# Two gated cross-attention layers on eight cores: the first attention's output product, and the row work behind it, one step later

## The chip, the cores and the metric

One Trainium2 chip, all eight of its cores; each core runs the same program on its own rotation of the batches, and nothing is exchanged between cores. The time is device microseconds (us) of the slowest core. TensorE multiplies matrices into PSUM, VectorE, ScalarE and GpSimd work on elements, and SyncE starts transfers. In the profile they are PE (with PEld for its weight loads), DVE, ACT, POOL and SP. Each engine takes its instructions in the order in which the program wrote them; a wait on a semaphore stands in that order too.

## The reference, cut to what matters

Two layers of cross-attention with gates, each followed by a feed-forward part, on 32 batches of 100 rows by 256:

```python
x = x + tanh(g_xattn[0]) * attn0(layernorm(x), ctx, ...)   # 16 heads, causal, padding mask, softmax
x = x + tanh(g_ffn[0]) * ffn0(layernorm(x), ...)           # scaled by maxima over ALL 32 batches
x = x + tanh(g_xattn[1]) * attn1(layernorm(x), ctx, ...)
x = x + tanh(g_ffn[1]) * ffn1(layernorm(x), ...)
```

The first feed-forward part scales by a maximum over all batches, so every core computes the first attention for all 32 batches; what follows is done for a core's own four.

## The kernel before, in words

The change touches one function, `stage_attn0` (lines 155 to 1131), the first attention. It writes the order of each engine out by hand as one loop per engine, `for t in range(B + 2)` with B = 32 (PE at line 651, ACT 807, DVE 999, POOL 1106, SP 453). One pass of that loop is called a step here. Step t works on three batches at once: it makes the probabilities of batch t and the scores of batch t+1 (`main`, `ahead`), turns and multiplies out batch t-1 (`tail`), and finishes the rows of batch t-2 (`behind`).

The score part of a batch runs in two halves of eight heads. PE writes plain scores into `b_S` (`scores`, line 563); DVE takes each row's maximum and writes its negative in two parts (`greatest`, 948, with lines 952, 957 and 959); PE turns that (`turn_minus`, 578, line 583, out `b_ST`); ACT places it beside the queries (`place_minus`, 760, line 764); PE writes the scores a second time, transposed and shifted by it (`shifted`, 587), and ACT takes the exponentials (`exps`, 769, line 773). `b_S` holds one half: the next `scores` waits for the maxima of the last.

The tail of a batch: PE multiplies the probabilities with the values (`weighted_v`, 597, line 605), ACT copies the result (818), PE transposes it (`turn_o`, 610), DVE divides by the sums (1023 and 1025, giving `b_on`), PE transposes that (`turn_rows` of `on`, 620), ACT rounds it to a high part (833, `b_onT_high`) and DVE subtracts to a low part (1044, `b_onT_low`), and PE makes the output product (`out_product`, 627). All of these results lie in one PSUM bank, `b_M`. The row work behind it: DVE adds the gated product to x (1005) and takes mean and variance (1009, 1011, 1013), POOL the inverse root (1110, 1112), ACT normalises (825, `b_xn`), PE transposes (`turn_rows` of `xn`), ACT copies the result out of `b_M` (`turned_rows`, 776, line 780, `xnT`), DVE takes the rows' largest magnitude (1036), and SP stores the copy (413).

Two waits keep `b_M` in order. `turn_o(t-1)` waits until line 1005 has read the last product (line 612). DVE's line 1044 in step t waits for the high part and, at line 1043, for a count of copies of line 780:

```python
dve.wait_ge(onT_ready, t)
wait_from_one(dve, xnT_ready, min(t - 1, B - 2))
dve.tensor_tensor(onT[1][:, :, :], M_[:, 0:C * T].rearrange("p (c n) -> p c n", c=C), onT[0][:, :, :],
                  ALU.subtract).then_inc(onT_low, 1)
```

That count reaches t-1 with the copy of batch t-2.

Between these stand pieces of other work, dealt out by `between(t, quarter, do)` (295): up to step 23 one projection after each half of scores, for batches to come, in a cycle of four steps. With t mod 4 = 2 the two pieces transpose rows of x (here "x-step"), with 3 they are the query projections ("q-step"), with 0 the key projections ("k-step"), with 1 the value projections ("v-step"). Each piece has a part on PE, one on ACT, one on DVE and some on POOL and SP, at the same quarter of each engine's step. In a v-step the second piece on ACT begins with four normalisations of rows to come (line 721). From step 24 on the pieces are transposes of weights and projections for the second attention, up to three a step. POOL also quantises weights (`quantise_weights`, 133).

Of the kernel before, what the change touches and what calls it, by code (L numbers as in the profile page):

```python
# [18 lines left out]
ALU = mybir.AluOpType  # L19
# [135 lines left out]
def stage_attn0(nc, ap, dram, keep, w4, ffw, w_gate, xnT, x_first, c_first, c_parts):  # L155
# [24 lines left out]
    with ExitStack() as ctx:  # L180
# [139 lines left out]
        with nc.Block() as block:  # L320
# [165 lines left out]
            def _(pe):  # L486
# [164 lines left out]
                for t in range(B + 2):  # L651
                    main, ahead, tail, behind = t < B, t < B - 1, 0 < t <= B, t > 1
                    if tail:
                        weighted_v(t - 1, 0)
                        weighted_v(t - 1, 1)
                    if t == B:
                        piece(NPIECES - 2)
                    if main:
                        turn_minus(t, 1)
                        shifted(t, 0)  # L660
                        shifted(t, 1)
                    if ahead:
                        scores(t + 1, 0)
                    between(t, 0, piece)
                    between(t, 1, piece)
                    if tail:
                        turn_o(t - 1)
                    if t == B:
                        piece(NPIECES - 1)
                    if t == 0:  # L670
                        stream_ones(nc, M_[0:T, 0:4 * T], keep["ones_ident"], 4)
                    if main:
                        shifted(t, 2)
                        shifted(t, 3)
                    between(t, 2, piece)
                    if tail:

                        pe.wait_ge(on_ready, t)
                    if behind and t != B:
                        turn_rows(xn, xn_ready, t - 2, C * T, xnT_mm)  # L680
                    if tail:
                        turn_rows(on, on_ready, t - 1, 0, onT_mm)
                    if ahead:
                        turn_minus(t + 1, 0)
                        scores(t + 1, 1)
                    between(t, 3, piece)
                    if t == B:
                        stream_ones(nc, SC[:, 0, 0:4 * T], keep["ones_ident"], 6)
                    if tail:
                        out_product(t - 1)  # L690
                    if t == B:
                        stream_ones(nc, SC[:, 0, 0:4 * T], keep["ones_ident"], 2)
                        pe.wait_ge(x1_ready, B)
                        turn_rows(xn, xn_ready, t - 2, C * T, xnT_mm)
                        stream_ones(nc, SC[:, 0, 0:4 * T], keep["ones_ident"], 6)
                    if t == 0:
                        pe.wait_ge(line_here, 2 * 16)
                        nc.tensor.matmul(M_[0:H, 0:LINE], rel, onehot, start=True, stop=True).then_inc(line_mm, 1)
# [3 lines left out]
            def _(act):  # L702
# [73 lines left out]
                def turned_rows(n):  # L776
# [3 lines left out]
                    nc.scalar.copy(xnT[v][:, :, :], M_[:, C * T:2 * C * T].rearrange("p (c n) -> p c n", c=C))\  # L780
                        .then_inc(xnT_ready, 1)

                def weight_high(w):
                    act.wait_ge(w_here[w], 16)
                    nc.scalar.activation(keep[w][0], raw[w], ACT.Copy, scale=DK ** -0.5 if w == "wq" else 1.0)\
                        .then_inc(w_round, 1)
# [20 lines left out]
                for t in range(B + 2):  # L807
                    main, ahead, tail, behind = t < B, t < B - 1, 0 < t <= B, t > 1
                    if main:
                        place_minus(t, 1)  # L810
                        exps(t, 0)
                        exps(t, 1)
                    if t == B:
                        piece(NPIECES - 2)
                    between(t, 0, piece)
                    if tail:
                        act.wait_ge(pv_mm, 2 * t)
                        nc.scalar.copy(o_sb[:, :], OP[:, 0:4 * T]).then_inc(o_ready, 1)
                    between(t, 1, piece)
                    if t == B + 1:  # L820
                        turned_rows(t - 3)
                    if behind:
                        act.wait_ge(rstd_ready, t - 1)
                        wait_from_one(act, xnT_mm, t - 2)
                        nc.scalar.activation(xn[:, :], x1[(t - 2) % SLOTS][:, :], ACT.Identity, bias=off[:, 0:1],
                                             scale=rstd[:, 0:1]).then_inc(xn_ready, 1)
                    if main:
                        exps(t, 2)
                        exps(t, 3)
                    between(t, 2, piece)  # L830
                    if tail:
                        act.wait_ge(onT_mm, t)
                        nc.scalar.copy(onT[0][:, :, :], M_[:, 0:C * T].rearrange("p (c n) -> p c n", c=C))\
                            .then_inc(onT_ready, 1)
                    if behind and t != B:
                        turned_rows(t - 2)
                    if ahead:
                        place_minus(t + 1, 0)
                    between(t, 3, piece)
                    if t == 0:  # L840
                        act.wait_ge(line_mm, 1)
                        nc.scalar.copy(keep["line"][:, :], M_[0:H, 0:LINE]).then_inc(line_ready, 1)
                    if t == B - 2:

                        act.wait_ge(turned, sum(BY_ACT(n) for n in range(NPIECES)))
                        nc.scalar.copy(w_gate[0][:, :], ffw["w_gate"][:, :]).then_inc(w_high, 1)
            @block.vector
            def _(dve):
# [149 lines left out]
                oT = M_[0:T, :].rearrange("p (h d) -> p h d", d=32)  # L998
                for t in range(B + 2):
                    main, ahead, tail, behind = t < B, t < B - 1, 0 < t <= B, t > 1  # L1000
                    if behind:
                        v = (t - 2) % SLOTS
                        dve.wait_ge(y_mm, t - 1)
                        dve.wait_ge(xb_ready, t - 1)
                        dve.scalar_tensor_tensor(out=x1[v][:, :], in0=M_[0:T, 0:D], scalar=keep["gates"][0:T, 0:1],
                                                 in1=xb[v][:, :], op0=ALU.mult, op1=ALU.add).then_inc(x1_ready, 1)
                        dve.wait_ge(x1_ready, t - 1)
                        wait_from_one(dve, xn_ready, t - 2)
                        dve.bn_stats(st[:, :], x1[v][:, :]).then_inc(stats, 1)
                        dve.wait_ge(stats, t - 1)  # L1010
                        dve.bn_aggr(mv[:, :], st[:, :]).then_inc(aggr, 1)
                        dve.wait_ge(aggr, t - 1)
                        dve.tensor_scalar(ve[:, :], mv[:, 1:2], EPS, None, ALU.add).then_inc(var_eps, 1)  # L1013
                    if ahead:
                        greatest(t + 1, 0)

                    several = 2 * t >= W_FIRST - AHEAD
                    between(t, 0, whole)
                    if several:
# [11 lines left out]
                        between(t, 1, piece)  # L1031
                    if not several:
                        between(t, 1, next_rows)
                    if behind:
                        dve.wait_ge(xn_ready, t - 1)
                        dve.tensor_reduce(keep["absmax"][0:T, t - 2:t - 1], xn[:, :], AX_X, ALU.max,
                                          apply_absolute_value=True).then_inc(absmax, 1)
                    if t == B:
                        piece(NPIECES - 1)
                    between(t, 2, whole)  # L1040
# [4 lines left out]
                                          ALU.subtract).then_inc(onT_low, 1)  # L1045
                    if ahead:
                        greatest(t + 1, 1)
                    between(t, 3, whole)
                    if t in W_SCALES:
                        dve.wait_ge(w_loaded[W_SCALES.index(t)], 16)  # L1050
# [7 lines left out]
            def _(pool):  # L1058
# [45 lines left out]
                for j in range(AHEAD):  # L1104
                    piece(j)
                for t in range(B + 2):
                    if t > 1:
                        pool.wait_ge(var_eps, t - 1)
                        wait_from_one(pool, xn_ready, t - 2)
                        pool.tensor_tensor(rstd[:, :], ve[:, :], keep["neg_half"][0:T, 0:1], ALU.pow).then_inc(pow1, 1)  # L1110
                        pool.wait_ge(pow1, t - 1)
                        pool.tensor_scalar(off[:, :], mv[:, 0:1], rstd[:, 0:1], -1.0, ALU.mult, ALU.mult)\
                            .then_inc(rstd_ready, 1)
                    if t < B:
                        wait_from_one(pool, x_loaded[t // G % XSLOTS], 16 * ((t // G + XSLOTS - 1) // XSLOTS))
                        if t == 0:
# [8 lines left out]
                        piece(NPIECES - 1)  # L1125
                    for half in range(2):
                        between(t, 2 * half, piece)
                        between(t, 2 * half + 1, piece)
                        if half == 0:
                            for k in range(min(W_STEPS, w_done(t)), min(W_STEPS, w_done(t + 1))):  # L1130
                                quantise_weights(pool, w4, k, w_scaled, w_chain)
# [1009 lines left out]
```

## Time and profile before

| what | us |
|---|---|
| three runs, median (lowest to highest) | 633.09 (632.44 to 633.21) |
| the profiled execution's own time | 633.0 |
| its span on the slowest core, core 7 | 631.2 |
| spans of all cores | 624.0 to 631.2 |
| PE busy / DVE busy / ACT busy / POOL busy in the span | 499.2 / 459.9 / 412.0 / 182.2 |

The span runs from the first to the last instruction of the slowest core; the run's own time is 1.8 us longer. A busy share is a mean over stages with different limits: the loop of the first attention fills about the first 330 us, then come the feed-forward part and the part for a core's own batches. In a timeline a row gives start and duration of a group of instructions; matmuls are pipelined, so the next one starts before the last has ended, and distances between starts tell more than durations.

### The profile page before, as it was taken

The numbers are of one execution on the slowest core, as the hardware profiler recorded it, in microseconds if no ns is written. First come the engines' busy times: TensorE is split into PE (matmuls) and PEld (weight loads), VectorE is DVE, ScalarE is ACT, GpSimd is POOL, SyncE is SP. The second block draws the span as 40 slices with busy tenths as digits, with TensorE's granted clock in tenths as the row PEclk, the third lists the DMA queues.
The fourth block names the chain that finished last, engine by engine and source line by source line (L and its number), as shares of the span: only waits on it lengthen the run. The fifth ranks groups of instructions, "written<-read, shape, count | busy, mean of one in ns | idle before, by whom it ended". The sixth has DMA issues, their size and how long they took to land. (4 is left out here: it accounts for less than half of the span.)

```text
span 631.2 us, 13528 instructions; the slowest of 8 cores (624.0 to 631.2 us)
## 1 busy us (share of the span) xinstructions
PE 499.2 (79%) x4915; PEld 427.2 (68%) x4915; DVE 459.9 (73%) x1045; ACT 412.0 (65%) x714; POOL 182.2 (29%) x231
## 2 busy tenths in 40 slices
PE   2759998989999999889996999998820018898884
PEld 2646887778888888767764999997720018476662
DVE  3626698998888887657664586399998975767962
ACT  3334877777878878776661475389995965366560
POOL 2311426668586766311211000300000002602000
PEclk9886999999999999999999899999985558768996
DMA  5799787877676757641624400000033026674000
GB/s 132 156 183 191 179 190 194 201 167 162 145 154 145 158 123 156 145 79 35 152 64 109 151 1 0 26 19 0 2 84 92 0 41 114 131 144 91 9 9 13
DMA packets 48109, 65.44 MB, mean 104 GB/s; under 512 B 15494, under 2 KB 44523, under 8 KB 46091
## 3 DMA queue, kind: packets, MB, share of 16 engines
q1 hardware_dynamic: 46555, 63.29, 45.3%
q10 hardware_dynamic: 1488, 1.29, 0.8%
q8 instruction: 40, 0.66, 0.5%
q14 instruction: 26, 0.21, 0.2%
HBM read 46.57 MB, written 17.95 MB: 102 GB/s over the span
## 5 line engine op out<-in xcount | busy, mean ns | idle before, releaser
L952 DVE TENSOR_REDUCE b_S<-b_S 100x8 f32<-100x800 f32 x64 | 63.7, 995 | 25.1 <-PE b_S L556 25.1
L764 ACT CAST b_qs<-b_ST 16x400 bf16<-16x400 f32 x128 | 56.0, 483 | 39.3 <-PE b_ST L583 38.5
L773 ACT ACTIVATE b_p<-b_ST 100x400 f32<-100x400 f32 x128 | 57.3, 500 | 5.3 <-PE b_ST L556 4.6
L73 PE MATMUL c_P<-up,late 128*128 128x400 f32 x288 | 54.8, 347 | 6.6 <-ACT up L1247 6.6
L73 PEld LDWEIGHTS c_P<-up,late 128*128 128x128 f32 x288 | 51.8, 188 | 9.4 <-ACT up L1247 9.3
L73 PE MATMUL c_P<-up,w_gate_high 128*128 128x400 f32 x192 | 51.8, 351 | 1.1 <-DVE up L1329 1.1
L1110 POOL TENSOR_TENSOR b_rstd<-b_ve,neg_half 100x1 f32<-100x1 f32 x32 | 17.8, 557 | 110.5 <-DVE b_ve L1013 110.5
L556 PEld LDWEIGHTS b_S<-b_ks,b_qs 96*100 96x100 bf16 x512 | 43.0, 128 | 6.2
L553 PE MATMUL b_S<-b_pad_rhs,ones_ident 101*100 101x400 bf16 x128 | 43.7, 341 | 4.0 <-issue 4.0
L556 PEld LDWEIGHTS b_ST<-b_qs,b_ks 112*100 112x100 bf16 x512 | 42.5, 127 | 6.0
L556 PE MATMUL b_S<-b_ks,b_qs 96*100 96x100 bf16 x512 | 45.4, 211 | 0.0
L556 PE MATMUL b_ST<-b_qs,b_ks 112*100 112x100 bf16 x512 | 44.9, 210 | 0.0
L553 PE MATMUL b_ST<-causal_rhs,b_pad_lhs 101*100 101x400 bf16 x128 | 43.3, 338 | 0.0
L86 PE MATMUL c_P<-ident,part 128*128 128x128 f32 x5 | 1.8, 393 | 52.4 <-DVE part L1422 32.8
L1903 DVE CUSTOM_DVE_ANT_0 h_biased<-h_S,late 100x361 f32<-100x361 f32 x64 | 32.4, 528 | 12.1 <-PE h_S L1615 11.9
L1995 POOL TENSOR_TENSOR h_rstd<-h_ve,neg_half 100x1 f32<-100x1 f32 x4 | 2.6, 646 | 127.3 <-DVE h_ve L117 127.3
L73 PEld LDWEIGHTS c_P<-up,w_gate_high 128*128 128x128 f32 x192 | 36.5, 193 | 1.7 <-DVE up L1329 1.7
L86 PEld LDWEIGHTS c_P<-ident,part 128*128 128x128 f32 x5 | 0.7, 171 | 53.5 <-DVE part L1422 33.2
L1247 ACT ACTIVATE gate<-c_P,scale 128x800 f32<-128x800 f32 x24 | 22.3, 929 | 22.1 <-PE c_P L73 22.1
L73 PE MATMUL c_P<-up,w_gate_low 128*128 128x400 f32 x96 | 33.6, 350 | 0.0
L1833 ACT ACTIVATE h_p<-h_p 121x600 f32<-121x600 f32 x24 | 16.9, 704 | 22.7 <-DVE h_p L1922 22.5
L605 PE MATMUL b_O<-b_p,b_va 100*17 100x100 f32 x1024 | 28.2, 250 | 0.0
(343 smaller groups left out, 1600.5 us busy)
## 6 DMA issues: line engine op xcount, KB each, us to landing
b_qs<-scratch_q SPq DMA_DIRECT2D x16, 400.0 KB, 7.9
scratch_k<-b_kp SPq DMA_DIRECT2D x8, 600.0 KB, 5.3
b_ks<-scratch_k SPq DMA_DIRECT2D x8, 600.0 KB, 7.4
scratch_q<-b_qp SPq DMA_DIRECT2D x7, 600.0 KB, 3.7
b_ks<-scratch_k SPq DMA_DIRECT2D x8, 400.0 KB, 8.6
b_qs<-scratch_q SPq DMA_DIRECT2D x16, 200.0 KB, 5.2
scratch_xn1T<-xnT SPq DMA_DIRECT2D x28, 100.0 KB
up<-scratch_xn1T SPq DMA_DIRECT2D x7, 400.0 KB, 6.5
```

Of the source, the lines that this page charges most:

```text
L73: last = nc.tensor.matmul(out, left[a](c), right[b](c), start=(n == 0), stop=(n == len(terms) - 1))
L553: nc.tensor.matmul(out[0:T, 0:4 * T], lhs, rhs[:, :, :].rearrange("p a n -> p (a n)"), start=True, stop=False, skip_group_check=True)
L556: last = nc.tensor.matmul(out[0:T, j * T:(j + 1) * T], left(heads + j), right(heads + j), start=False, stop=True, skip_group_check=True)
L605: last = nc.tensor.matmul(OP[r:r + DV, g * T:(g + 1) * T], va[t // G % VSLOTS][0:T, t % G, head, :], p[2 * h + j // QUARTER][:, j % QUARTE ...
L764: nc.scalar.copy(qs[t // G % 2][STACK:ROWS, HALF * h + 4 * b:HALF * h + 4 * b + 4, t % G * T:(t % G + 1) * T], ST[(4 * t + 2 * h) % len(ST ...
L773: nc.scalar.activation(p[r][:, :, :].rearrange("p j n -> p (j n)"), ST[n % len(ST)][0:T, 0:4 * T], ACT.Exp).then_inc(p_ready, 1)
L952: dve.tensor_reduce(top.rearrange("p (a j) -> p a j", a=2), SC[:, :, 0:4 * T].rearrange("p a (j n) -> p a j n", n=T), AX_X, ALU.max)\
L1110: pool.tensor_tensor(rstd[:, :], ve[:, :], keep["neg_half"][0:T, 0:1], ALU.pow).then_inc(pow1, 1)
L1247: nc.scalar.activation((gate, up)[phase][:, m:m + 2, cols(group(phase, t))], P_[:, j % BANKS:j % BANKS + 2, 0:GT], ACT.Abs if phase and t ...
L1833: nc.scalar.activation(p[i % NP][:, :, :], p[i % NP][:, :, :], ACT.Exp).then_inc(p_ready, 1)
L1903: dve.tensor_tensor_reduce(biased[j % 2][:, :], SC[j % 2][:, 0:S], bias[0:T, HALF * h + j, 0:S], 1.0, -3.0e38, ALU.add, ALU.max, top[h][:, ...
L1995: pool.tensor_tensor(rstd0[:, :], ve0[:, :], keep["neg_half"][0:T, 0:1], ALU.pow).then_inc(rstd0_ready, 1)
```

## The change

In steps 2 to 31 the output product of batch t-2 moves from the end of step t-1 into step t, behind the first half of scores of batch t+1. On DVE lines 1005 to 1013 move behind the first `greatest`, and line 1036 moves behind the second. POOL's inverse root moves behind the addition of x and the first quarter's piece. ACT's normalisation moves behind the rounding of `onT`, and its copy of the transposed rows to the end of the step; PE's transposes of these rows move to the end of the step too. The lines of SP are as before. Lines 1041 to 1044 are as before.

```diff
@@ tensor engine @@
                     if ahead:
                         scores(t + 1, 0)
+                    if behind and t <= B:
+                        out_product(t - 2)
                     between(t, 0, piece)
                     between(t, 1, piece)
...
                         pe.wait_ge(on_ready, t)
-                    if behind and t != B:
+                    if t > B:
                         turn_rows(xn, xn_ready, t - 2, C * T, xnT_mm)
                     if tail:
                         turn_rows(on, on_ready, t - 1, 0, onT_mm)
...
                     between(t, 3, piece)
+                    if behind and t < B:
+                        turn_rows(xn, xn_ready, t - 2, C * T, xnT_mm)
                     if t == B:
                         stream_ones(nc, SC[:, 0, 0:4 * T], keep["ones_ident"], 6)
-                    if tail:
                         out_product(t - 1)
@@ scalar engine @@
+                def normalise_rows(t):
+                    act.wait_ge(rstd_ready, t - 1)
+                    wait_from_one(act, xnT_mm, t - 2)
+                    nc.scalar.activation(xn[:, :], x1[(t - 2) % SLOTS][:, :], ACT.Identity, bias=off[:, 0:1],
+                                         scale=rstd[:, 0:1]).then_inc(xn_ready, 1)
...
-                    if behind:
-                        act.wait_ge(rstd_ready, t - 1)
-                        wait_from_one(act, xnT_mm, t - 2)
-                        nc.scalar.activation(xn[:, :], x1[(t - 2) % SLOTS][:, :], ACT.Identity, bias=off[:, 0:1],
-                                             scale=rstd[:, 0:1]).then_inc(xn_ready, 1)
+                    if t >= B:
+                        normalise_rows(t)
                     if main:
                         exps(t, 2)
                         exps(t, 3)
...
-                    if behind and t != B:
+                    if behind and t < B:
+                        normalise_rows(t)
+                    if t > B:
                         turned_rows(t - 2)
                     if ahead:
                         place_minus(t + 1, 0)
                     between(t, 3, piece)
+                    if behind and t < B:
+                        turned_rows(t - 2)
@@ vector engine @@
+                    if ahead:
+                        greatest(t + 1, 0)
                     if behind:
                         v = (t - 2) % SLOTS
                         dve.wait_ge(y_mm, t - 1)
...
-                    if ahead:
-                        greatest(t + 1, 0)
-
...
-                    if behind:
-                        dve.wait_ge(xn_ready, t - 1)
-                        dve.tensor_reduce(keep["absmax"][0:T, t - 2:t - 1], xn[:, :], AX_X, ALU.max,
-                                          apply_absolute_value=True).then_inc(absmax, 1)
...
                     if ahead:
                         greatest(t + 1, 1)
+                    if behind:
+                        dve.wait_ge(xn_ready, t - 1)
+                        dve.tensor_reduce(keep["absmax"][0:T, t - 2:t - 1], xn[:, :], AX_X, ALU.max,
+                                          apply_absolute_value=True).then_inc(absmax, 1)
@@ gpsimd @@
-                    if t > 1:
-                        pool.wait_ge(var_eps, t - 1)
-                        wait_from_one(pool, xn_ready, t - 2)
-                        pool.tensor_tensor(rstd[:, :], ve[:, :], keep["neg_half"][0:T, 0:1], ALU.pow).then_inc(pow1, 1)
...
                         between(t, 2 * half, piece)
+                        if half == 0 and t > 1:
+                            pool.wait_ge(var_eps, t - 1)
+                            wait_from_one(pool, xn_ready, t - 2)
+                            pool.tensor_tensor(rstd[:, :], ve[:, :], keep["neg_half"][0:T, 0:1], ALU.pow).then_inc(pow1, 1)
...
                         between(t, 2 * half + 1, piece)
```

## Rows read from the trace of the kernel before

**Rows 1.** Busy time by window: window, its length, PE, PEld, DVE, ACT, POOL, clock, DMA.

```profile
173.42:205.99 32.57, 31.12 (x410) 27.38 (x409) 27.36 (x75) 26.48 (x61) 23.91 (x28) 1.00 0.70 154
```

**Rows 2.** What PE waited for, 71.84 to 328 us: total, times, longest.

```profile
PE b_M L86 <- DVE b_on L1025: 7.9, 9, 1.4
```

**Rows 3.** Timeline of PE through step 15, a q-step: start, duration.

```profile
180.75 0.88 PE L605 MATMUL b_O<-b_p,b_va 100*17 100x100 f32 x32
181.56 0.25 PE L583 MATMUL b_ST<-ones_ident,b_minus 100*112 100x100 bf16 x1
...
182.37 0.34 PE L553 MATMUL b_S<-b_pad_rhs,ones_ident 101*100 101x400 bf16 x1
...
184.23 0.60 PE L86 MATMUL b_M<-ident,b_o_sb 128*100 128x128 f32 x4
...
185.87 0.34 PE L86 MATMUL b_M<-ident,b_on 100*128 100x100 f32 x2
...
186.78 0.43 PE L73 MATMUL b_PJ<-b_rowsT_high,wq_high 128*128 128x400 f32 x1
...
187.96 0.28 PE L73 MATMUL b_M<-wo_high,b_onT_high 128*100 128x256 f32 x1
...
188.75 0.45 PE L605 MATMUL b_O<-b_p,b_va 100*17 100x100 f32 x12
```

**Rows 4.** Timeline of DVE through step 15.

```profile
181.53 0.48 DVE L1005 SCALAR_TENSOR_TENSOR b_xb<-b_M,gates,b_xb 100x256 f32<-100x256 f32 x1
...
182.72 0.15 DVE L1013 TENSOR_SCALAR b_ve<-b_mv 100x1 f32<-100x1 f32 x1
183.28 1.00 DVE L952 TENSOR_REDUCE b_S<-b_S 100x8 f32<-100x800 f32 x1 [0.41 <-PE b_S L556]
...
184.52 0.17 DVE L959 SCALAR_TENSOR_TENSOR b_minus<-b_S,b_minus 100x8 bf16<-100x8 f32 x1
184.87 0.26 DVE L1023 RECIPROCAL b_rsum<-b_M 100x16 f32<-100x16 f32 x1 [0.18 <-PE b_M L86]
185.16 0.42 DVE L1025 TENSOR_TENSOR b_on<-b_M,b_rsum 100x256 f32<-100x256 f32 x1
...
186.70 0.40 DVE L1036 TENSOR_REDUCE absmax<-b_xn 100x1 f32<-100x256 f32 x1
187.02 0.35 DVE L1044 TENSOR_TENSOR b_onT_low<-b_M,b_onT_high 128x200 fp32r<-128x200 f32 x1
```

**Rows 5.** Timeline of ACT through step 15.

```profile
184.92 0.59 ACT L825 ACTIVATE b_xn<-b_xb,b_off,b_rstd 100x256 f32<-100x256 f32 x1
...
186.24 0.33 ACT L833 CAST b_onT_high<-b_M 128x200 fp32r<-128x200 f32 x1
186.46 0.33 ACT L780 COPY xnT<-b_M 128x200 f32<-128x200 f32 x1
186.82 0.87 ACT L764 CAST b_qs<-b_ST 16x400 bf16<-16x400 f32 x2
188.16 0.59 ACT L709 ACTIVATE b_qp<-b_PJ,bq_sb 128x400 bf16<-128x400 f32 x1 [0.47 <-PE b_PJ L73]
```

**Rows 6.** What DVE waited for, 71.84 to 328 us: total, times, longest.

```profile
DVE b_onT_low L1044 <- ACT xnT L780: 10.8, 18, 1.4
```

**Rows 7.** Timeline of POOL in step 15.

```profile
183.62 0.26 POOL L1112 TENSOR_SCALAR b_off<-b_mv,b_rstd 100x1 f32<-100x1 f32 x1
```

**Rows 8.** Busy time by window, between `greatest` and line 1005 at the turn from step 15 to step 16.

```profile
188.69:190.90 2.21, 2.21 (x51) 1.80 (x50) 2.12 (x5) 1.08 (x4) 0.77 (x1) 1.00 0.82 162
```

**Rows 9.** Timeline of ACT at the end of step 17, a v-step.

```profile
204.65 2.08 ACT L721 ACTIVATE b_rows<-b_x,b_off,b_rstd 100x256 f32<-100x256 f32 x4
```

**Rows 10.** DMA issues: count, size of each, median us from issue to landing.

```profile
b_qs<-scratch_q SPq DMA_DIRECT2D x16, 400.0 KB, 7.9
```

**Rows 11.** Busy time by window, steps 24 to 30.

```profile
253.89:318.79 64.90, 59.36 (x709) 48.06 (x708) 42.20 (x110) 45.73 (x104) 15.32 (x24) 1.00 0.43 96
```

**Rows 12.** Busy time by window, a stretch of the feed-forward part.

```profile
480.00:500.00 20.00, 0.66 (x2) 0.26 (x2) 18.63 (x27) 17.72 (x15) 0.00 (x0) 0.50 0.08 19
```

More of the change, by code:

```diff
@@ L1106, in _ @@
                 for t in range(B + 2):
-                    if t > 1:
-                        pool.wait_ge(var_eps, t - 1)
-                        wait_from_one(pool, xn_ready, t - 2)
-                        pool.tensor_tensor(rstd[:, :], ve[:, :], keep["neg_half"][0:T, 0:1], ALU.pow).then_inc(pow1, 1)
-                        pool.wait_ge(pow1, t - 1)
-                        pool.tensor_scalar(off[:, :], mv[:, 0:1], rstd[:, 0:1], -1.0, ALU.mult, ALU.mult)\
-                            .then_inc(rstd_ready, 1)
                     if t < B:
@@ L1127, in _ @@
                         between(t, 2 * half, piece)
+                        if half == 0 and t > 1:
+                            pool.wait_ge(var_eps, t - 1)
+                            wait_from_one(pool, xn_ready, t - 2)
+                            pool.tensor_tensor(rstd[:, :], ve[:, :], keep["neg_half"][0:T, 0:1], ALU.pow).then_inc(pow1, 1)
+                            pool.wait_ge(pow1, t - 1)
+                            pool.tensor_scalar(off[:, :], mv[:, 0:1], rstd[:, 0:1], -1.0, ALU.mult, ALU.mult)\
+                                .then_inc(rstd_ready, 1)
                         between(t, 2 * half + 1, piece)
```

## The prediction

> **What bounds the kernel now.** I read the stage first, by windows. Four steps of the first attention, 14 to 17, take 32.57 us [rows 1]: PE is busy for 31.12 of them, DVE for 27.36, ACT for 26.48, all at the upper of TensorE's two clock levels (granted 1.00, 2.4 GHz). So PE sets the pace, with DVE and ACT close behind: a delay of more than a microsecond a step on any of the three must lengthen the step. PE's own waits come next: the longest in total over the stage is that of the transposes for `b_on`, 7.9 us in nine long cases, the worst 1.4 [rows 2]. PE is thus held, where it is held, by DVE's place in the step. Then I read one step on three engines, the q-step 15 [rows 3 to 5]. It lasts from the product with the values at 180.75 to the next at 188.75, 8.00 us. From here on I count from the turning of the maxima at 181.56, so that a number like 3.13 is us behind that point.
>
> The reader should see in step 15 that the second `greatest` follows line 1044 at once: its first instruction comes 0.27 us behind the start of the subtraction. While it works, PE has the second projection, the output product and the product with the values to do, and so meets the next turning of the maxima without a wait. That cover is what the change takes apart.
>
> **The part that decides: line 1044 and its wait.** DVE's subtraction in step t waits for the copy of batch t-2's transposed rows by ACT. Before, that copy directly follows the rounding it needs anyway (186.46 behind 186.24 [rows 5]); even so it is what DVE stood waiting for 18 times, 10.8 us in all [rows 6]. After, the same count is awaited, as lines 1041 to 1044 are unchanged, but the copy of batch t-2 is the last thing ACT does in step t. Queued behind the waiting subtraction on DVE is the second `greatest`; PE's next turning waits for that, and ACT's `place_minus` and the shifted scores wait for the turning. So I work the q-step through, each duration from the rows of step 15.
>
> - The first half of scores starts at 0.81 (182.37), and `greatest` at 1.72 (183.28). It ends at 3.13 (184.69), a length of 1.41 [rows 3, 4].
> - Line 1005 now follows it: 0.48, to 3.65; through line 1013 this group lasts 1.34 (181.53 to 182.87), so to about 4.5 [rows 4].
> - PE meanwhile does the scores (0.70), the moved output product (187.96 to 188.75, 0.79) and the projection (1.18, 186.78 to 187.96): free at 3.5 [rows 3]. The product is read by line 1005 at 3.17, so it is in time. `turn_o` must now wait for line 1005, to 3.7. The product's 0.79 is therefore hidden between scores and `turn_o`; without that wait it would add its length to the step.
> - The reciprocal needs `turn_o` (0.64 from start to start, so 4.3) and DVE (4.5). It and `b_on` take 0.71, to 5.2 [rows 3, 4]; before, this end lay at 4.02. PE's transposes of `b_on` start at 5.3, the second projection 0.91 later at 6.2, and it ends at 7.4.
> - ACT rounds 0.37 behind the transposes, at 5.67, then normalises: 5.9 to 6.5. POOL's inverse root ends 1.0 behind line 1013 (182.87 to 183.88), at 5.5, so it hides behind the rounding [rows 4, 5, 7]; with that cover gone up to 1.0 would be added. `place_minus` ends at 7.25. The projection's copy starts 1.38 behind the projection (188.16 against 186.78), 7.6 to 8.2. Only now comes the copy awaited: to 8.4. PE's transposes for it (no more than 0.34 behind 7.4) are ready by 7.8.
> - DVE: subtraction 8.5 to 8.85, `greatest` to 10.2. The next turning is at 10.2 instead of 8.0. PE, done with the product with the values (0.81) at 8.4, waits 1.8 us for it.
>
> The moved line 1036, 0.40, falls behind the second `greatest`, where DVE then has 1.7 us until the next scores; with the projection's part of 0.6 to follow it, it hides. If DVE were late there, as in a k-step, it would cost its 0.4.
>
> The other steps differ in what stands ahead of ACT's last copy. In an x-step the projection's copy is ready early: 7.25 and about 0.5, and the turning comes at 9.8. In a k-step DVE begins late, since 2.21 us of other work follow its last `greatest` [rows 8]; with line 1036 that makes `greatest` 0.65 later, 10.8. In a v-step the four normalisations of 2.08 us [rows 9] now stand ahead of the copy: `place_minus` to 7.25, these to 9.3, copy to 9.6, turning at 11.4. The four together: 9.8 + 10.2 + 10.8 + 11.4 = 42.2 against 32.57, so +9.6. Steps 2 to 23 are 5.5 such cycles: **+53 us**.
>
> Steps 24 to 30 take 64.90 us now [rows 11]. Three of them have at most a short weight transpose behind the second scores: 9.8 each as in an x-step. Four have a projection there and a DVE part ahead of the reciprocal: a q-step's 10.2 and some 0.8 more, 11. That is 29.4 + 44 = 73.4, **+8.5**. In steps 31 and 32 the last subtraction is late in the same way, but no `greatest` is left; I put **+1**.
>
> SP's queue: the store of the copy moves to the step's end, with all behind it. The loads that come next are those of the queries, issued in the v-step at about 10, four one behind the other; with 7.9 to landing [rows 10] they are there at 18 to 20, and the scores that use them start a v-step, an x-step and 0.8 later, at 22. Hidden, with 2 us to spare; if that were used up, a stall of 1 or 2 us in each cycle would follow. POOL's quantising moves by 3 us and has slack: 23.91 busy of 32.57 [rows 1].
>
> Sum: 53 + 8.5 + 1 = 62.5 on the profiled execution's own 633.0 (its span is 631.2; the median of three runs is 633.09): **695 us**.
>
> The trace of before can't show the new wait. Its low end is nothing for the wait itself (644, below); its high end is this sum with the lower clock added. I take the sum, since rows 6 show DVE already waiting on that copy at its early place.
>
> **The clock.** Over four steps PE is granted 1.00 while busy for 31.12 of 32.57 us [rows 1]; where it is busy for 0.66 of 20 us it is granted 0.50, the lower level of 1.2 GHz [rows 12]. What 30 steps with 2.5 us of standing still in each get is between these, nearer to the first. The Trainium skill (TensorE: Matmul & The Clock Gate, section "What's actually happening") puts it that "the default state is throttled, and activity releases the throttle". By that rule the standing still could cost more than its own length, which is the second rival below; by the rows alone the sum stands at 695.
>
> **The rivals.**
> 1. The wait at line 1043 is met early, so that only the reordering counts. Then the second `greatest` runs from 6.4 to 7.8, an x-step is 7.9, a q-step 8.4 (its projection, transposes and product with the values), a k-step 9.05, a v-step 8.7: 34.05, +1.5 a cycle or +11 in all, 644. For it: nothing but that DVE's data do not depend on those rows. Against: the count in the code.
> 2. The chain is as forecast and the clock falls at times. About 4.4 us of a step's chain are PE's (scores, `turn_o`, transposes, projection); at the lower level they double. In one step of ten that is +13, 708; in one of four +33, 728. For it: PE stands for 1.8 us in one piece and for some 0.7 more. Against: PE still works for three quarters of each step.
> 3. Faster: the output product leaves the stretch between the second scores and the product with the values, so PE is there 0.79 us earlier, and line 1036 no longer delays the second `greatest` by 0.4. If `b_on` came no later than today, at 4.0, PE would lose its remaining standing time, 1.45 us a cycle [rows 1], or 11 us: 622. It decides in favour only if `b_on` ends before PE is through with the shifted scores and `greatest` starts with the scores' end. Against: `b_on` at 5.2, and line 1043.
>
> **How the numbers follow.** A chance of 0.57 for the forecast, whose own bounds are 0.3 us a step either way over 30 steps, 686 to 704; 0.25 for rival 2; 0.10 for rival 1 and what lies between it and the forecast; 0.03 for rival 3; 0.05 for more than 728 or other mishaps. The range takes the forecast, half of what lies below it and most of rival 2: 678 to 722. About 0.2%, 1.3 us, is what a measurement of this kernel can tell from no change. Only rival 3 is faster by more than that; within it lies almost nothing, 0.02; slower 0.95.
>
> **What would show it.** Right: DVE's line 1044 waits for ACT's copy about 30 times for a total of 50 us or more; PE's turning of the maxima waits for DVE about 1.8 us a step, where it hardly waits today; steps of 9.8, 10.2, 10.8 and 11.4 in a cycle; `turn_o` waits for line 1005 instead of ACT; windows still at 1.00. Wrong: line 1044 right behind the rounding, or a `greatest` that starts with the end of the scores; a granted clock of 0.50 inside the stage; PE waiting for the loads of queries.

## The result and the profile after

The changed kernel takes 721.91 us in the median of its runs against 633.09, a ratio of 1.1377 (95% interval 1.134 to 1.1414). Its profiled execution took 719.87 us, with a span of 718.1 us on core 3, the slowest. The forecast was 695, its range 678 to 722: the time lies at the range's very end, 27 us above the forecast and inside the second rival's 708 to 728. Some executions ran longer with one die's cores at a lower granted clock (here 742.46 us, with 0.79 to 0.81 on cores 4 to 7); ratios leave them out, medians keep them, except that of the last experiment, where four of twelve were such.

The busy time by window answers to [rows 1] and [rows 11]. The first four windows are steps 18 to 21 of the kernel after, from one turning of the maxima to the next: an x-step, a q-step, a k-step and a v-step. Then come steps 2 to 23 and steps 24 to 30.

```profile
258.97:269.52 10.55, 8.14 (x97) 7.01 (x97) 6.24 (x17) 5.98 (x14) 5.44 (x7) 0.84 0.68 125
269.52:280.92 11.40, 9.52 (x101) 8.52 (x101) 6.84 (x19) 6.17 (x14) 7.44 (x9) 0.85 0.35 100
280.92:291.62 10.70, 8.17 (x101) 7.00 (x101) 8.04 (x25) 6.92 (x15) 4.90 (x8) 1.00 0.61 113
291.62:303.25 11.63, 8.60 (x113) 7.77 (x113) 6.18 (x17) 7.94 (x17) 4.76 (x7) 1.00 0.26 78
74.48:325.18 250.70, 195.57 (x2240) 171.75 (x2237) 154.99 (x410) 147.60 (x329) 116.77 (x144) 0.89 0.51 116
325.18:407.37 82.19, 64.60 (x708) 52.20 (x708) 41.12 (x110) 47.17 (x104) 15.24 (x24) 0.94 0.35 77
```

The reader should see two things. The k-step and the v-step, at a granted clock of 1.00, take 10.70 and 11.63 us where 10.8 and 11.4 were worked out. The x-step and the q-step take 10.55 and 11.40 where 9.8 and 10.2 were worked out, and these two are granted 0.84 and 0.85: for a part of each, TensorE ran at the lower of its two levels. Over the 22 steps the grant is 0.89, where [rows 1] have 1.00. Step 15, a q-step, shows where it falls: PE's turning had waited 2.22 us, until 225.26, and the stretch that follows runs at the lower level.

```profile
226.08:229.20 3.12, 3.12 (x22) 2.87 (x20) 1.52 (x4) 1.62 (x4) 0.79 (x2) 0.51 0.76 236
```

What DVE waited for, and then what PE waited for, in the kernel after, from 74.48 to 407 us: total, times, longest.

```profile
DVE b_onT_low L1049 <- ACT xnT L783: 82.5, 29, 4.2
```

```profile
PE b_ST L583 <- DVE b_minus L969: 56.6, 28, 2.9
PE b_M L86 <- DVE b_xb L1017: 5.8, 7, 1.2
```

DVE's subtraction, line 1049 now, stands waiting for ACT's copy of the rows 82.5 us in all, against 10.8 [rows 6]. PE's turning of the maxima waits for DVE 28 times, 56.6 us, and `turn_o` waits for line 1005, now 1017, in seven steps.

The timeline of DVE late in step 15 of the kernel after shows where that wait stands. PE's turning begins this step at 225.26.

```profile
234.94 0.37 DVE L1049 TENSOR_TENSOR b_onT_low<-b_M,b_onT_high 128x200 fp32r<-128x200 f32 x1 [2.18 <-ACT xnT L783]
235.22 0.99 DVE L962 TENSOR_REDUCE b_S<-b_S 100x8 f32<-100x800 f32 x1
```

The same stretch on ACT:

```profile
232.11 0.33 ACT L839 CAST b_onT_high<-b_M 128x200 fp32r<-128x200 f32 x1
232.33 0.61 ACT L789 ACTIVATE b_xn<-b_xb,b_off,b_rstd 100x256 f32<-100x256 f32 x1
232.96 0.88 ACT L767 CAST b_qs<-b_ST 16x400 bf16<-16x400 f32 x2
234.03 0.60 ACT L712 ACTIVATE b_qp<-b_PJ,bq_sb 128x400 bf16<-128x400 f32 x1 [0.19 <-PE b_PJ L73]
234.52 0.32 ACT L783 COPY xnT<-b_M 128x200 f32<-128x200 f32 x1
```

And PE at the next turning:

```profile
236.66 0.25 PE L583 MATMUL b_ST<-ones_ident,b_minus 100*112 100x100 bf16 x1 [1.69 <-DVE b_minus L969]
```

The rounding that the subtraction needs is done at 232.44, but the copy it also awaits ends at 234.84, behind the normalisation, `place_minus` and the projection's copy. DVE stands for 2.18 us, the second `greatest` starts only then, and PE meets its end 1.69 us late. In [rows 4, 5] copy, subtraction and `greatest` follow each other between 186.46 and 187.29.

### The profile page after: what moved, and what is told of

It reads as the page before. It is cut to its first block and busy times, and to the rows that moved or that the text cites. A ratio compares the mean times of both kernels' runs of the same rounds, so it can differ in the third digit from the quotient of the medians.

```text
span 718.1 us, 13528 instructions; the slowest of 8 cores (713.2 to 718.1 us)
## 1 busy us (share of the span) xinstructions
PE 529.9 (74%) x4915; PEld 453.9 (63%) x4915; DVE 460.1 (64%) x1045; ACT 416.3 (58%) x714; POOL 181.8 (25%) x231
## 5 line engine op out<-in xcount | busy, mean ns | idle before, releaser
L1049 DVE TENSOR_TENSOR b_onT_low<-b_M,b_onT_high 128x200 fp32r<-128x200 f32 x32 | 11.7, 367 | 85.5 <-ACT xnT L783 84.9
L583 PE MATMUL b_ST<-ones_ident,b_minus 100*112 100x100 bf16 x64 | 15.0, 234 | 59.8 <-DVE b_minus L969 59.8
L556 PEld LDWEIGHTS b_S<-b_ks,b_qs 96*100 96x100 bf16 x512 | 48.1, 142 | 7.7
L583 PEld LDWEIGHTS b_ST<-ones_ident,b_minus 100*112 100x112 bf16 x64 | 8.3, 130 | 67.8 <-DVE b_minus L969 64.8
L556 PEld LDWEIGHTS b_ST<-b_qs,b_ks 112*100 112x100 bf16 x512 | 45.7, 135 | 6.8
L556 PE MATMUL b_S<-b_ks,b_qs 96*100 96x100 bf16 x512 | 49.9, 225 | 0.0
L553 PE MATMUL b_S<-b_pad_rhs,ones_ident 101*100 101x400 bf16 x128 | 47.5, 371 | 1.6 <-issue 1.6
L556 PE MATMUL b_ST<-b_qs,b_ks 112*100 112x100 bf16 x512 | 47.8, 219 | 0.0
L553 PE MATMUL b_ST<-causal_rhs,b_pad_lhs 101*100 101x400 bf16 x128 | 45.7, 357 | 0.8 <-ACT b_qs L767 0.8
```

The costliest lines, as they stand in the source:

```text
L553: nc.tensor.matmul(out[0:T, 0:4 * T], lhs, rhs[:, :, :].rearrange("p a n -> p (a n)"), start=True, stop=False, skip_group_check=True)
L556: last = nc.tensor.matmul(out[0:T, j * T:(j + 1) * T], left(heads + j), right(heads + j), start=False, stop=True, skip_group_check=True)
L583: nc.tensor.matmul(ST[n % len(ST)][0:ROWS, 4 * T:5 * T], minus[:, :], keep["ones_ident"][0:T, :], start=True, stop=True, skip_group_check= ...
```

## The experiments

**The wait put back by one batch.** DVE's wait is one count lower; in its place PE's transposes of the rows wait for the subtraction, so that both still take their turn on the bank `b_M`.

```diff
-                        wait_from_one(dve, xnT_ready, min(t - 1, B - 2))
+                        wait_from_one(dve, xnT_ready, min(t - 2, B - 2))
...
                     if behind and t < B:
+                        pe.wait_ge(onT_low, t)
                         turn_rows(xn, xn_ready, t - 2, C * T, xnT_mm)
```

> The change with the subtraction's wait put back by one batch (it waits for the copy of batch t-3, long done), and PE's transposes of the rows made to wait for the subtraction instead, so that the shared bank stays in order. If the wait behind the late copy is the cause: the second greatest follows the scores at once, steps of about 7.9, 8.4, 9.05 and 8.7 us, 644 us (636 to 655), the stage at clock 1.00, PE's turning of the maxima waiting under 10 us in all. If the reordering itself (turn_o behind line 1005, the late quotient) is the cause, or the clock falls for another reason: above 690 us.

661.31 us, a ratio to the kernel before of 1.0394 (1.0344 to 1.0445). Two thirds of the loss are gone, and the turning of the maxima no longer waits; but the time is 17 us over what was expected, and the grant over steps 2 to 23 is 0.94, where 1.00 was expected. PE's longest wait in this kernel, from 70 to 335 us, is a new one:

```profile
PE b_S L553 <- issue: 13.5, 5, 3.0
```

This is the first matmul of a half of scores, at the start of a group's scores, whose semaphores are those of the loads of keys and queries. SP's timeline before one of these waits, the end of its own v-step:

```profile
187.16 0.38 SPq L413 DMA_DIRECT2D scratch_xn1T<-xnT  x1
187.65 1.80 SPq L98 DMA_DIRECT2D b_qs<-scratch_q  x4
```

The loads of the queries stand in SP's queue behind the store of the copied rows, and that store behind ACT's late copy; they were issued only at 187.65, when PE was already in the x-step (186.05 to 193.85), 6.2 us ahead of the q-step's turning at 193.85, after which they are used. They take 7.9 to land [rows 10]: from the end of the issue, 189.45, that is 197.35, and PE begins the half of scores at 197.30. This is argued from order and times; the fifth experiment shows it.

**Fillers where PE waits.** The change as it is, with eight matmuls that compute nothing used.

```diff
                         weighted_v(t - 1, 1)
+                    if behind and main:
+                        pe.wait_ge(m_ready, 4 * t + 2)
+                        stream_ones(nc, ST[4 * t % len(ST)][0:T, 0:4 * T], keep["ones_ident"], 8)
```

> The change with eight matmuls of 400 columns (some 1.4 us at the upper clock) put on PE behind the product with the values, where it stands waiting 1.8 to 2.9 us a step; they compute nothing that is used. If the 27 us by which the change came out above the forecast of 695 are the clock's: granted clock 1.00 in the stage, 700 us (690 to 708), steps of 9.9, 10.2, 10.7 and 11.6 us. If the chain itself is longer than worked out: 718 us or more, as the fillers only fill.

702.44 us, 1.107 (1.1027 to 1.1112): 19 us less than the change. The windows of steps 14 to 17, of all 22 steps, and of steps 24 to 30:

```profile
203.87:213.78 9.91, 8.10 (x105) 6.54 (x105) 6.13 (x17) 5.97 (x14) 5.06 (x6) 1.00 0.82 142
213.78:223.94 10.16, 9.61 (x108) 7.88 (x109) 6.73 (x19) 6.16 (x14) 7.19 (x9) 1.00 0.35 102
223.94:234.63 10.69, 9.65 (x108) 7.92 (x108) 8.04 (x25) 6.92 (x15) 5.46 (x9) 1.00 0.72 126
234.63:246.24 11.61, 10.08 (x121) 8.67 (x121) 6.18 (x17) 7.91 (x17) 6.19 (x7) 1.00 0.33 99
72.84:308.77 235.93, 205.19 (x2413) 169.37 (x2412) 153.40 (x410) 146.89 (x328) 116.85 (x144) 1.00 0.56 126
308.77:386.15 77.38, 70.00 (x764) 54.72 (x764) 40.93 (x110) 47.09 (x104) 15.23 (x24) 1.00 0.43 83
```

With the grant at 1.00 throughout, the steps take 9.91, 10.16, 10.69 and 11.61 us: the forecast's 9.8, 10.2, 10.8 and 11.4, each within 0.2. The 22 steps take 235.93 instead of 250.70 us; in the kernel before it was 182.05:

```profile
71.84:253.89 182.05, 170.49 (x2238) 149.38 (x2237) 155.17 (x411) 144.88 (x330) 117.63 (x144) 1.00 0.73 165
```

Inside the q-step the places agree too: counted from its turning at 213.78, the awaited copy ends at 8.33 and the next turning comes at 10.16, where 8.4 and 10.2 were worked out.

```profile
221.79 0.32 ACT L786 COPY xnT<-b_M 128x200 f32<-128x200 f32 x1
222.21 0.37 DVE L1052 TENSOR_TENSOR b_onT_low<-b_M,b_onT_high 128x200 fp32r<-128x200 f32 x1 [2.17 <-ACT xnT L786]
223.94 0.25 PE L583 MATMUL b_ST<-ones_ident,b_minus 100*112 100x100 bf16 x1 [0.20 <-DVE b_minus L972]
```

So the chain was sized right and the excess was mostly the clock.

**The copy one place earlier.** The wait stays, and PE's transposes of the rows and ACT's copy stand ahead of the last quarter's piece.

```diff
@@ tensor engine @@
-                    between(t, 3, piece)
                     if behind and t < B:
                         turn_rows(xn, xn_ready, t - 2, C * T, xnT_mm)
+                    between(t, 3, piece)
@@ scalar engine @@
-                    between(t, 3, piece)
                     if behind and t < B:
                         turned_rows(t - 2)
+                    between(t, 3, piece)
```

> The change with PE's transposes of the rows and ACT's copy of them one place earlier, ahead of the last quarter's piece; the wait is left as it is. If the place of the copy behind that piece (in a v-step behind four normalisations) makes up part of the wait: turning of the maxima at about 9.3, 9.3, 9.95 and 9.3, so 4.3 us a cycle and 32 us in all less than the change: 690 us, and down to 663 where the clock holds as well. If the wait ends with something else (the inverse root, the normalisation): within 5 us of the change, 717 to 727.

686.87 us, 1.0834 (1.0782 to 1.0887): 35 us less than the change. Steps 18 to 21:

```profile
232.65:242.16 9.51, 6.79 (x97) 5.69 (x97) 6.12 (x17) 6.10 (x15) 4.75 (x6) 1.00 0.83 143
242.16:251.68 9.52, 8.30 (x101) 6.93 (x101) 6.74 (x19) 6.27 (x14) 6.89 (x9) 1.00 0.39 117
251.68:261.71 10.03, 8.32 (x101) 6.93 (x101) 8.03 (x25) 7.03 (x15) 6.22 (x9) 1.00 0.74 134
261.71:271.21 9.50, 8.75 (x112) 7.75 (x112) 6.17 (x17) 7.67 (x17) 5.42 (x7) 1.00 0.25 77
```

The v-step, which had four normalisations ahead of the copy, falls by 2.1 us, and in this cycle x-, q- and v-steps take the same 9.5. Even one place earlier, the awaited copy keeps a step near 9.5. The clock did not hold everywhere: over steps 2 to 23 the grant is 0.96, with four q-steps at 0.73 to 0.84 that take 10.8 to 12.2 us; the 663 named for a clock that holds was not reached.

**That copy alone, in the kernel before.** Nothing else of the change is in it.

```diff
-                    if behind and t != B:
+                    if behind and t > B:
                         turned_rows(t - 2)
                     if ahead:
                         place_minus(t + 1, 0)
                     between(t, 3, piece)
+                    if behind and t < B:
+                        turned_rows(t - 2)
```

> The kernel before, with one thing of the change alone: ACT's copy of the transposed rows at the end of the step. Output product, maxima and all else stay. If the copy's place is enough to hold DVE's subtraction and with it the second greatest: steps longer by about 1.3 to 1.7 us, 679 us (670 to 700). If a copy of 0.33 us costs no more than its length wherever it stands: 633 to 643.

691.86 us, 1.0903 (1.086 to 1.0947). One copy of 0.33 us, moved to the end of the step, costs 57 us (691.86 against 634.96 for the kernel before beside it), 13 more than the 679 expected. A part of that is the clock's, not sized here: the grant over steps 2 to 23 is 0.95. Of the steps that stayed at 1.00, q-steps take 9.6 against 8.0 and k-steps 10.5 against 8.6: longer by 1.6 and 1.9, where 1.3 to 1.7 was expected. The longest waits of DVE, and then of PE, from 70 to 370 us:

```profile
DVE b_onT_low L1046 <- ACT xnT L780: 66.5, 28, 3.5
```

```profile
PE b_M L73 <- DVE b_onT_low L1046: 41.5, 28, 2.0
```

Here the output product is still at the step's end, so PE's wait shows at the product instead of at the turning. The product also waits for the same count of copies by itself (in `out_product`), so the late copy reaches PE by two ways here; the profile names the one that ends last, by DVE's subtraction, as in the change.

**The wait put back, and SP's store behind the loads.** The first experiment's edits, and on SP:

```diff
-                    if t > 1:
-                        store(t - 2)
...
                     between(t, 3, piece)
+                    if t > 1:
+                        store(t - 2)
```

> The first experiment (the change with the subtraction's wait put back) with one more edit: SP's store of the copied rows stands behind the loads of the last quarter instead of ahead of them. If the 17 us by which that experiment missed 644 are the queries' loads, held behind the store: PE waits at the first half of scores no more (14.7 us in six waits there), the q-steps fall from about 12 to 8.4, the clock holds at 1.00, 641 us (636 to 647). If the loads are late for another reason, or the clock falls by itself: 655 us or more.

642.54 us, 1.0135 (1.0101 to 1.0169). What PE waited for longest from 70 to 335 us, and the windows of steps 14 to 17:

```profile
PE b_M L86 <- DVE b_xb L1018: 13.4, 19, 2.1
```

```profile
178.48:186.29 7.81, 6.66 (x101) 5.63 (x97) 5.35 (x15) 6.67 (x17) 3.14 (x4) 1.00 0.96 218
186.29:194.69 8.40, 8.05 (x100) 6.96 (x101) 7.14 (x20) 6.41 (x16) 7.52 (x9) 1.00 0.40 88
194.69:203.75 9.06, 8.07 (x105) 6.97 (x101) 8.69 (x25) 6.92 (x15) 5.95 (x10) 1.00 0.79 147
203.75:212.43 8.68, 8.49 (x117) 7.72 (x113) 6.71 (x17) 6.86 (x15) 7.20 (x7) 1.00 0.55 132
```

The wait at the scores is gone, and 18.8 us with it (661.31 less 642.54; 16.4 by the two ratios): the loads held behind the store, with the fall of the clock that came with the wait (0.94 over steps 2 to 23 there, 0.99 here), account for what the first experiment was over its expectation. The steps take 7.81, 8.40, 9.06 and 8.68 us: what the first rival worked out for the reordering alone (7.9, 8.4, 9.05, 8.7). PE's longest wait is now `turn_o` for line 1005, which the change put behind a `greatest`. Its longest case, 2.1 us, lies in the one q-step that still came out long: 113.86 to 125.77, 11.91 us at a grant of 0.86.

**SP's store behind the loads, in the change itself.** The same edit on SP, with the wait left as the change has it.

> The change itself with SP's store behind the loads and nothing else. If, as forecast, the loads are hidden in the change's longer steps: within 5 us of it, 717 to 727. If the store in SP's queue is part of the change's cost: 705 us or less.

722.89 us, 1.1384 (1.1346 to 1.1421), against 1.1377 for the change: no difference. In its longer steps the loads are hidden.

**An edit to the kernel before that has nothing of the change**, tried because [rows 2, 8] show DVE late in k-steps.

```diff
-                    if j % PIECES == PIECES - 1 and g + 1 < NG and j != AHEAD - 1:
+                    if g + 1 < NG and (j % PIECES == Q0 if j >= AHEAD else j == PIECES - 1):
                         c_below(g + 1)
```

> The kernel before with one edit that has nothing of the change: DVE's subtraction for the next group's context (0.98 us) one piece earlier, where DVE has room in a q-step, instead of ahead of the k-step's line 1005. If PE's wait for the quotient in k-steps (0.84 us) is DVE's backlog there: k-steps of 8.1 instead of 8.6, 630 us (628 to 632). If it is not: 633, or up to 2 us more as the q-step's second greatest comes later.

637.45 us, 1.0032 (1.0001 to 1.0063): no gain, and perhaps a small loss. Steps 15 and 16 of it:

```profile
182.54:191.01 8.47, 8.13 (x105) 6.95 (x102) 7.89 (x19) 5.97 (x15) 6.77 (x7) 1.00 0.54 120
191.01:199.27 8.26, 7.91 (x105) 7.05 (x102) 7.06 (x24) 6.63 (x16) 5.97 (x8) 1.00 0.72 150
```

The k-step gains about 0.35 us (8.26 against 8.60 in the kernel before) and the q-step loses 0.47 (8.47 against 8.00): the room that DVE seemed to have in the q-step was in use. None of these versions beats the kernel before.

## Why the prediction was right, and where not

- **The part that decides** was right. The wait at line 1043, unchanged in the text, became the longest of the stage because what it counts was moved: put back by one batch, it gives back the greater part of the loss (first experiment), and the copy alone, put late in the kernel before, brings a loss of 9%.
- **The step lengths** were right to 0.2 us, as the fillers show at an undisturbed clock. For steps 2 to 23 that is 235.93 us against 182.05 before, +54 where +53 was worked out.
- **The clock is the step that failed.** The prediction took the grant to stay near 1.00 and gave its falling a chance of 0.25; it named a clock of 0.50 inside the stage as a sign of being wrong, and that sign is there (0.51 from 226.08 to 229.20). In the change the grant is 0.89 over the 22 steps; the fillers bring it back to 1.00 and the time from 721.91 to 702.44. So some 19 of the 27 us above the forecast are the clock's, and the case that came true is the second rival. Its price was on the high side: between levels of 1.00 and 0.50, a mean of 0.89 is some 22% of the time at the lower one (an estimate), close to the one step in four for which it put +33. "PE still works for three quarters of each step" was true and no argument: behind waits of 1.7 to 2.9 us the upper level was lost all the same. The Trainium skill's rule in TensorE: Matmul & The Clock Gate, section "What's actually happening" ("the default state is throttled, and activity releases the throttle"), agrees with these rows: 0.89 with the standing still, 1.00 with fillers in it. That the time stayed inside the range at all is owed to the share of it given to the second rival and, with 0.09 us to spare, to luck.
- **Steps 24 to 30** were sized too small: with the fillers, seven steps from 308.77 take 77.38 us, where 73.4 was worked out (64.90 before); the last four of them take 46.9 instead of 44, the first three 30.5 instead of 29.4. That is 4 of the 27 us. About 1 more stands ahead of step 2, which starts at 72.84 instead of 71.84, and about 1 in steps 2 to 23; what is left, some 1.5 us, is less than the spread of the fillers' runs (701.61 to 705.21).
- **SP's queue** was right for the change: the store moved behind the loads changes nothing in it. The prediction's condition, that the two microseconds to spare could be used up, came true in the first experiment, where shorter steps laid the loads bare; the price was higher than the 1 to 2 us a cycle named there: up to 3.0 a wait, and q-steps of 12.1 to 13.9 us at grants of 0.75 to 0.86, against 8.4.
- **The reordering alone** (first rival) was right in size: +11 us was worked out, and a ratio of 1.0135, some 9 us, measured with the wait and the loads out of the way. In steps 2 to 23 this kernel takes 8.5 us more than the one before; PE waits 12.6 us there for line 1005, which it did not wait for before, and 4.1 for `b_on`, against 7.3 for `b_on` and 2.9 for `b_o_sb` before. That line 1005 ahead of `turn_o` makes up the whole of this remainder is therefore argued from PE's waits, not shown; a kernel without that wait was not tried, as both lie in one bank.

## What to carry to other kernels

When work is moved by a step, look for counted waits that the diff leaves alone: a count that was met for free at the old place can hold an engine at the new one, and all that is queued behind it. Read every queue, SP's too, for what now stands behind the moved part; a cover that suffices in a slow version can be gone in the next, faster one. And a stall on TensorE may cost more than its length: price the case that the granted clock falls, and fill the wait with matmuls to tell the two apart.

## What the hardware showed that was not expected

Matmuls that compute nothing made the kernel faster by 19 us: eight of 400 columns in PE's wait held the granted clock at 1.00. Without them it fell to the lower level in pieces, although no wait of PE for DVE was longer than 2.9 us and PE was busy for 195.57 of 250.70 us. In the cycle shown it fell in the x-step and the q-step (0.84 and 0.85), behind the longest waits, and not in the k- and v-steps. That is no rule: the first three k-steps (from 95.79, 143.87 and 191.64) were granted 0.85 too, behind waits of 1.69 us, and in the sixth experiment, which is as long as the change, three v-steps were granted 0.83 to 0.87. What decides which step falls stays open.
